# Message sums of a graph network: one DRAM table per layer in place of two alternating tables and one of all layers

**Profile.** The page is one execution under the profiler, slowest core; times in us unless marked ns, Lnnn a source line. Parts: engine busy times, 40 slices in busy tenths (PEclk is TensorE's granted clock), DMA queues, the critical chain, the costliest instruction groups (busy, mean ns, idle before and its releaser), DMA issues. The chain is left out here.

```text
span 6044.3 us, 69533 instructions
## 1 busy us (share of the span) xinstructions
PE 5766.8 (95%) x18244; PEld 3040.4 (50%) x18244; DVE 5016.5 (83%) x7726; ACT 4084.4 (68%) x6953; POOL 3964.6 (66%) x3021
## 2 busy tenths in 40 slices
PE   6999998999999999999999999999999899999997
PEld 3455554555555555455555455455554455555553
DVE  6989886888888888888888888888888788887774
ACT  4876787667667667677676676676766655546885
POOL 6778877883865838838648568388388886160854
PEclk9999999999999999999999999999999999999998
DMA  5523210331432332333223224224134534132331
GB/s 73 50 65 81 66 32 5 78 58 36 78 63 41 63 77 38 59 75 52 55 60 60 53 46 83 48 46 78 46 67 86 106 75 81 57 86 83 105 103 55
DMA packets 305379, 387.78 MB, mean 64 GB/s; under 512 B 134787, under 2 KB 151226, under 8 KB 305002
## 3 DMA queue, kind: packets, MB, share of 16 engines
q1 hardware_dynamic: 167402, 297.66, 16.6%
q0 software_dynamic: 137600, 85.68, 14.7%
HBM read 201.32 MB, written 179.70 MB: 63 GB/s over the span
## 5 line engine op out<-in xcount | busy, mean ns | idle before, releaser
L799 POOL DMA_INDIRECT ring<-message_sums,owner x2000 | 2666.3, 1333 | 1292.5 <-DMA message_sums_of_layers<-sums 602.9
L989 ACT ACTIVATE work<-bank,eps 128x500 f32<-128x500 f32 x1775 | 1191.3, 671 | 952.5 <-PE bank L943 787.3
L943 PE MATMUL bank<-work,mean 128*128 128x500 f32 x3550 | 1764.7, 589 | 32.0 <-ACT work L964 24.6
L908 PE MATMUL bank<-work,w_all 128*128 128x500 f32 x2500 | 1244.4, 589 | 39.3 <-DMA agg_rows<-message_sums_of_layers 9.3
L925 PE MATMUL bank<-picked,rel 128*128 128x500 f32 x2500 | 1144.8, 588 | 4.8 <-DVE scanned L1016 1.5
L991 ACT ACTIVATE work<-work 128x500 f32<-128x500 f32 x1775 | 1101.3, 620 | 56.3
L1005 DVE SCALAR_TENSOR_TENSOR picked<-kind,source 128x500 f32<-128x500 uint8 x1650 | 1032.9, 674 | 82.5 <-PE bank L925 73.6
L1091 DVE SCALAR_TENSOR_TENSOR work<-bank,vec,work 128x500 f32<-128x500 f32 x1250 | 910.0, 733 | 201.0 <-PE bank L908 109.2
L936 PE MATMUL bank<-high,center_r 128*128 128x500 f32 x1348 | 934.5, 693 | 15.3 <-DVE low L1062 12.4
L972 ACT ACTIVATE high<-work,vec 128x500 fp32r<-128x500 f32 x961 | 671.1, 704 | 385.2 <-PE bank L937 314.3
L943 PEld LDWEIGHTS bank<-work,mean 128*128 128x128 f32 x3550 | 637.7, 191 | 532.0 <-issue 386.6
(11 more groups left out here) (105 smaller groups left out, 5881.5 us busy)
## 6 DMA issues: line engine op xcount, KB each, us to landing
message_sums<-sums SPq DMA_DIRECT2D x275, 250.0 KB
message_sums_of_layers<-sums SPq DMA_DIRECT2D x275, 250.0 KB
agg_rows<-message_sums_of_layers SPq DMA_DIRECT2D x220, 250.0 KB
ring<-message_sums,owner POOLq DMA_INDIRECT x2000, 4.2
rows<-in_x SPq DMA_DIRECT2D x100, 250.0 KB
out<-rows SPq DMA_DIRECT2D x100, 250.0 KB
rows<-message_sums_of_layers SPq DMA_DIRECT2D x55, 250.0 KB
stage<-in_edge_type SPq DMA_DIRECT2D x100, 125.0 KB, 4.3
```

The lines of the kernel that those rows point to most:

```text
L799: pool.indirect_dma_start(dest[:, c * D:(c + 1) * D], None, a, bass.IndirectOffsetOnAxis(ap=index[:, at:at + 1], axis=0)).then_inc(done, 16)
L908: last = pe.matmul(dest[:, 0:COLS], weight(st), st.x, start=True, stop=agg is None, skip_group_check=True)
L943: pe.matmul(product_bank("v", st)[:, 0:COLS], mean[:, :], sq_buf[st.n % SQUARES], start=True, stop=True).then_inc(s["v"], 1)
L989: act.activation(rstd, product_bank("v", st)[:, 0:COLS], ACT.Ln, bias=eps[:, 0:1]).then_inc(s["ln"], 1)
```

**Timings so far.**

| | before |
|---|---|
| time, median of 3 runs | 6096.39 us (6073.63 to 6100.64) |
| profiled execution | 6046.07 us, span 6044.3 us |
| mean granted TensorE clock | 0.985 |
| TensorE busy | 5766.8 us (95%) |
| VectorE busy | 5016.5 us (83%) |
| ScalarE busy | 4084.4 us (68%) |
| GpSimd busy | 3964.6 us (66%) |
| moved by DMA | 387.78 MB, mean 64 GB/s |

**Computes.**

```python
edge_index = jnp.stack([src, dst])

def layer(x, params):
    Wr, Wo, b, g, be = params
    h = jnp.einsum('nd,rdk->rnk', x, Wr)
    msg = h[annotation_edges_type, src]
    agg = jax.ops.segment_sum(msg, dst, num_segments=n_nodes)
    out = jax.nn.relu(agg + x @ Wo + b)
    y = out + x
    mu = jnp.mean(y, axis=-1, keepdims=True)
    var = jnp.mean(jnp.square(y - mu), axis=-1, keepdims=True)
    return (y - mu) * jax.lax.rsqrt(var + LN_EPS) * g + be, None

x = _layernorm(x + scan(layer, x))       # 10 layers
xw = jnp.einsum('rof,nf->rno', W, x)     # 16 relations
x = _layernorm(x + jax.ops.segment_sum(xw[edge_type_16, src], dst, n_dst))
```

**Change tried.** One tensor for each of the eleven states replaces the three tables. Each sums tile is stored once; the gathers of a layer and the targets' fetches of that layer read the same tensor. The semaphores count one transfer a tile where they counted two, and the zero row is written ten times ahead of the work where it was written twice. The model that orders the work and all its costs are unchanged.

```diff
-    sums_now = [nc.dram_tensor(f"message_sums_{i}", [TABLE, D], F32, kind="Internal").ap() for i in range(2)]
-    table = nc.dram_tensor("message_sums_of_layers", [(LAYERS + 1) * EDGES, D], F32, kind="Internal").ap()
+    table = [nc.dram_tensor(f"message_sums_{l}", [TABLE, D], F32, kind="Internal").ap() for l in range(LAYERS + 1)]
...
-                for now in sums_now:
-                    sp.dma_start(now[EDGES:TABLE, :], zero_row).then_inc(s["stored"], 16)
-                sp.wait_ge(s["stored"], 48)
+                for l in range(LAYERS):
+                    sp.dma_start(table[l][EDGES:TABLE, :], zero_row).then_inc(s["stored"], 16)
+                sp.wait_ge(s["stored"], 16 + 16 * LAYERS)
...
         def stored(eng, g):
-            eng.wait_ge(s["store0"], 32 * (g // 2 + 1))
+            eng.wait_ge(s["store0"], 16 * (g // 2 + 1))
             if g:
-                eng.wait_ge(s["store1"], 32 * ((g + 1) // 2))
+                eng.wait_ge(s["store1"], 16 * ((g + 1) // 2))
...
-                    at = st.layer * EDGES + st.tile[1] * ROWS
-                    sp.dma_start(agg_buf[k % AGGS], table[at:at + ROWS, :].rearrange("(p c) d -> p (c d)", c=CH)
+                    sp.dma_start(agg_buf[k % AGGS], node_rows(table[st.layer], st.tile[1])
...
-                    sp.dma_start(node_rows(sums_now[l % 2], t), sums[g % 2]).then_inc(s[f"store{g % 2}"], 16)
-                    sp.dma_start(node_rows(table, l * ETILES + t), sums[g % 2]).then_inc(s[f"store{g % 2}"], 16)
+                    sp.dma_start(node_rows(table[l], t), sums[g % 2]).then_inc(s[f"store{g % 2}"], 16)
...
-                    gather_eight(here, sums_now[st.layer % 2], owner, st.tile[1], got)
+                    gather_eight(here, table[st.layer], owner, st.tile[1], got)
...
                     if st.g >= 2:
-                        act.wait_ge(s[f"store{st.g % 2}"], 32 * (st.g // 2))
+                        act.wait_ge(s[f"store{st.g % 2}"], 16 * (st.g // 2))
```

**Estimate beforehand.** The prediction took TensorE to bound the kernel. Gathers starting earlier (5 to 10 us) and lighter queues (14 us) made about 20 us, 0.3%: 6096 - 20 = 6076 us, range 6035 to 6108 us.

**After the run.** Faster: a run takes 1.4% less time than it did.

The changed kernel takes 6000.44 us (median of 4 runs, 5997.99 to 6002.95), against 6085.37 us (4 runs, 6073.63 to 6100.64) for the kernel before on the same chip: a ratio of 0.9859, 95% interval 0.9839 to 0.9879. It is 1.4% faster. Its four runs lie within 5 us of one another, the four of before within 27 us.

A forecast was written before the change was run, and what follows sets the result against it.

The forecast's parts named there:

- TensorE bounds the kernel: Where the layers' sums are stored and gathered: TensorE is the limit, busy for 5766.8 of 6044.3 us.
- every engine's order of work stays: Whole kernel: TensorE's instructions and the order in which every engine issues its work stay as they are; no size given.
- the change can only act through waits of TensorE: On TensorE: the change can only shorten or lengthen its waits, with 107.6 us, 1.8%, as the ceiling.
- way to the slower side: Gathers and targets' fetches share a table, transfers shift waits, TensorE loses clock: 35 us more, 6130 us; slower by over 0.5%: 0.08.
- the issue of 275 DMAs fewer is off the path: On the issuing engine: 70 to 95 us of store issues saved, off the path because that engine mostly waits.
- Gathers that start earlier: Before each of ten layers' gathers: one store to land saves 1 to 2 us, half reaching TensorE, 5 to 10 us.
- Lighter queues: TensorE's waits for node rows (56.6 us) and targets' sums (14.4 us): perhaps a fifth less, 14 us.
- The base of the sum: TensorE's waits in the trace spanning 6044.3 us, 107.6 us reachable; the saving was taken from a time of 6096 us.

**Why the forecast gave less than a quarter of the gain.**

The main cause: the 70 MB of the second stores, 250 KB beside each store that is needed, slowed the transfers that ran at the same time, and TensorE waited above all for the node rows that came late. With a second store of the same size put back, into a table that nobody reads, the kernel was as slow as before (ratio 0.9991, 0.9976 to 1.0006) and TensorE waited 71.0 us for node rows; with that store cut to an eighth of its bytes, at the same number of issues, packets and waits, it took 56.7 us less and waited 24.9 us.

The 100 node tiles go through ten lanes, each with one buffer. A tile's rows are fetched only after the last tile of its lane has landed in DRAM, so a turn of a lane is a store and a load in series. The table has the means of the 90 turns of each trace, worked out from the increases of the transfers' semaphores, beside TensorE's waits for node rows.

| kernel | store, issue to landing | load, issue to landing | whole turn | TensorE's waits |
|---|---|---|---|---|
| before | 7.1 us | 8.3 us | 16.0 us | 56.6 us |
| before, second trace | 7.4 | 8.6 | 16.6 | 74.2 |
| changed, full second store put back | 7.4 | 8.5 | 16.5 | 71.0 |
| changed, full second store that nobody waits for | 7.5 | 8.7 | 16.7 | 69.2 |
| changed, second store of an eighth | 6.4 | 7.7 | 14.7 | 24.9 |
| changed | 6.2 | 7.6 | 14.4 | 29.9 |

The model that fixed the order of work reckons 7.0 us for a landing (`LANDED` in the kernel), 14 us for the two of a turn. With one store the turn is near that; with two it is 2 us or more over, and the waits are about two to three times as long.

Point by point. The forecast was 6076 us, 6035 to 6108, most likely within 0.5%; measured were 6000.44 us, 1.4% faster. The time fell by 85 us where 20 were forecast.

- That TensorE bounds the kernel and that every engine's order of work stays held: the same 18244 matmuls.
- That the change can only act through waits of TensorE was too narrow. Between the traces waits fell by 24.8 us and busy time by 20.0 us. In the four stretches of 250 us that gained most, idle time fell from 42.3 to 15.5 us and the granted clock, the share of full speed, rose from 0.98 or 0.99 to 1.00 in each. By the means of 0.985 and 0.986 the clock makes some 7 us of the 20.0, as an estimate from rounded figures (0.015 x 6044.3 less 0.014 x 5999.5); the rest stays open. Between the full second store and the one of an eighth the clock was 0.987 in both traces, and busy time fell by only 6.5 us beside 50.4 us of waits: waits are most of the gain. The forecast had the clock only in its way to the slower side.
- That the issue of 275 DMAs fewer is off the path held, within what was measured: with all issues kept and an eighth of the bytes most of the gain stayed (0.9908, 0.9884 to 0.9931).
- Gathers that start earlier were put at 5 to 10 us. Between the first two traces TensorE's waits for them went from 63.4 to 63.2 us, which shows nothing of it. But the kernel with a full second store that nobody waits for took 13.7 us less than the one that waits for both stores, and TensorE waited 59.2 us for gathers against 65.7, and 3.9 us for the targets' sums against 7.8. So this term was right in kind and of about the right size.
- The step that failed: "Lighter queues may take a fifth off the 56.6 and 14.4 us: 14 us". The wait was the right one and its size was not. The waits for node rows fell by 47%, from 56.6 to 29.9 us, between the first two traces, and by 65%, 46.1 us, when only the bytes of the second store were cut. The forecast gives no row for its fifth, which is close to the share of the bytes (70 of 388 MB). But a wait is only what a landing takes beyond its slack: a turn became no more than 10% shorter (16.0 to 14.4 us), and the wait was halved. The delay also falls on a few turns: in one of them the store took 12.4 us to land, the load 12.7 us, and TensorE stood 3.41 us.
- The base of the sum was wrong too. Its waits came from an execution of 6046 us, shorter than all timed runs (6074 to 6101 us), and were set against a median of 6096 us, which a fourth run brought to 6085 us; that is 11 of the 76 us by which the forecast was off. Nothing in the sum took up the gap of 50 us. The trace was low in the very wait that the change shortens: with two full stores three later traces have 69.2 to 74.2 us of it, against 56.6 us. Whether the gap as a whole is this wait stays open: the two traces of before differ by 20.4 us in span and by 17.6 us in node-row waits, but with the full second store put back the span was 6044.6 us at 71.0 us.
- The way to the slower side, gathers and targets reading one table, did not occur. With the new tables and the second store the kernel was neither faster nor slower than before.

What is not settled by this is how the gain divides. Node rows are the main victim, not the only one. With 90 of the 100 loads of node rows left out of both kernels (later tiles start from rows already there), one store in place of two still was worth 38.2 us, 0.64%, and the waits for gathered sums were 85.0 us with two stores and 56.5 us with one. With one late transfer out of the way, another was late. All these kernels were timed apart from the first comparison, beside the kernel before and not beside the changed one.

The Trainium skill, page "DMA: Bandwidth & Descriptors", section on queues, rings and completion order, says that each DMA engine takes turns between the queue rows that have work for it. The traces fit it as far as they go: stores taken from the hardware queue shortened the median landing of gathers on the software queue from 4.2 to 3.9 us, and with a full second store put back it was 4.3 us. In what order an engine served the two they don't show.

The same page of the Trainium skill, in the section on why a DMA increments its semaphore by 16, says that a transfer is split over the largest number of engines up to 16 that divides the slowest dimension of both its sides; for the 125 partitions here that would be 5 engines. The traces agree. In each of the six traces of the table, each of the 100 loads and 100 stores of node rows raised its semaphore six times: once, mostly about 0.4 us after the issue, and then five times as it landed. Each of the 25 stores of 250 KB from 128 partitions (`source_rows<-source`) raised it sixteen times. The fastest store of 125 partitions landed 3.9 us after its issue, the fastest of 128 after 2.0 us. By that rule the sums stores and the node rows crowd on a few engines while the mean share of all 16 stays at 0.3 to 0.4. Whether it is there that they slow one another, and whether the second store would have cost less in a shape of 128 partitions, no run here tests.

**What to carry to other kernels.**

Bytes of a transfer that nobody waits for are not free when transfers with little slack run beside them: look for chains of two landings (a store that must land before a load may start) in the stretches where the bytes are moved, not at the mean DMA share. A wait is what a landing takes beyond its slack, so a turn 10% shorter can halve the wait: price it by the landing and the slack, not by a share of the wait. When the profiled execution is shorter than every timed one, take a second trace before a wait is priced; here the same wait was 56.6 us in one and 74.2 us in the other. And count how often a transfer raises its semaphore as it lands: 250 KB that did so five times took 3.9 us at best, 250 KB that did so sixteen times 2.0 us.

**What the runs showed of the hardware that was not expected.**

- With one fixed order of work the kernel with doubled stores still scattered over 59 us in 25 runs (6028.01 to 6086.86 us) and over 27 us in 4; the changed one over 5 us in 4 (5997.99 to 6002.95 us), and the one with an eighth of the bytes over 14 us in 4.
- A transfer of 125 partitions raised its semaphore six times, one of 128 partitions sixteen times, and a store of 250 KB of the first kind took 3.9 us at best, one of the second 2.0 us.
- At a mean DMA share of 0.32 to 0.40 of the 16 engines in the four stretches named above, transfers of 250 KB already slowed one another: with a second store of full size beside each sums store a node store took 7.4 us to land on average and a load of node rows 8.5 us, with one of an eighth 6.4 and 7.7 us.
- Leaving out 23 MB of loads moved waits rather than removing them: node rows 56.6 to 18.0 us, gathered sums 63.4 to 85.0 us.
